# Transposes ahead of the up product in the experts, and the first dispatch's counting ahead of the barrier

### What is the reference?

```python
def _L0_ffn_ref(x, w_fc, w_proj, w_gate):           # 8 experts, top 2 per token
    router_probs = softmax(einsum('btc,ce->bte', x, w_gate))
    top_p, top_i = top_k(router_probs, 2)
    top_p = top_p / sum(top_p)
    h_all = einsum('btc,che->bthe', x, w_fc.reshape(C, H, NE))
    h = gelu(take(h_all, top_i), approximate=True)
    o_all = einsum('bthk,hce->btcke', h, w_proj.reshape(H, C, NE))
    return einsum('btck,btk->btc', take(o_all, top_i), top_p)

def _L1_ffn_ref(x, Wg, W1, b1, W2, b2):             # 3 experts, top 1 per sequence
    scores = softmax(mean(x, axis=1) @ Wg.T)
    sel = top_k(scores, 1)
    h = gelu(einsum('bth,ehf->betf', x, W1) + b1, approximate=False)
    y = einsum('betf,efh->beth', h, W2) + b2
    return einsum('beth,be->bth', y, scores * one_hot(sel, E))

h = _L0_tok_ref(x, ...)
h = h + _L0_attn_ref(_layernorm(h), ...)
h = h + _L0_ffn_ref(_layernorm(h), ...)
h = h + _L1_attn_ref(_layernorm(h), ...)
h = h + _L1_ffn_ref(_layernorm(h), ...)
```

### What does the change do?

In the experts' program of TensorE, the transposes of a tile now stand ahead of the up product of the tile before it; before, they stood behind it. The counting of the first dispatch (the picked experts as floats, the one-hot marks, the running count over them, each partition's own counts, two narrow constants, and the two matmuls that sum the counts) has become a stage of its own, `count_pairs`, whose programs stand at the end of the first part, ahead of the barrier. Its results stay in memory and PSUM for the second part. Its arrays share the room of `logits2`, which the second dispatch fills much later; an unused array `iota16` goes.

```diff
--- before.py
+++ after.py
@@ -160,7 +160,8 @@
             s.hold_inputs(m)
             with ExitStack() as both:
                 projection = project_in(nc, m, s, banks, both)
-                merge_frames(nc, dram, m, s, banks, projection, state_space(nc, dram, m, s, w, ps, projection, -(-nc.sbuf_base // 32) * 32))
+                mixing = state_space(nc, dram, m, s, w, ps, projection, -(-nc.sbuf_base // 32) * 32)
+                merge_frames(nc, dram, m, s, banks, projection, mixing, count_pairs(nc, m, s, banks, mixing))
             nc.clear_and_free_semaphores(s.semaphores)
             nc.all_engine_barrier()
         with ExitStack() as late:
@@ -242,10 +243,16 @@
         self.out_row1 = sb("out_row_by_slot", [P, T1], U32)
         self.expert1 = sb("expert1", [P, T1], I32)
         self.token1 = sb("token1", [P, T1], U32)
+        self.running = sb("running", [P, E1 + 1, 2 * TILES])
         self.logits2 = sb("logits2", [P, TILES * (P // BLK) * E2])
+
+        marks, picks = E1 * TILES, E1 * TILES + 2 * TILES
+        self.one_hot = self.logits2[:, 0:marks].bitcast(BF16).rearrange("p (e a) -> p e a", e=E1)
+        self.picked = self.logits2[:, marks:picks].rearrange("p (i k) -> p i k", k=2)
+        self.own_pairs = self.logits2[:, picks:picks + E1 // 2].bitcast(BF16)
+        self.tiles = self.logits2[:, picks + E1 // 2:picks + E1 // 2 + E1 + 1]
         self.ones16 = sb("ones16", [P, P], BF16)
         self.before16 = sb("before16", [P, P], BF16)
-        self.iota16 = sb("iota16", [P, P], F16)
         self.expert2 = sb("expert2", [P, T2], I32)
         self.token2 = sb("token2", [P, T2], U32)
         self.score_slot = sb("score_by_slot", [P, T2])
@@ -258,6 +265,7 @@
         self.w_qkv_loaded = ctx.enter_context(nc.semaphore("w_qkv_loaded"))
         self.qkv_zeroed = ctx.enter_context(nc.semaphore("qkv_zeroed"))
         self.wg_loaded = ctx.enter_context(nc.semaphore("wg_loaded"))
+        self.pairs_counted = ctx.enter_context(nc.semaphore("pairs_counted"))
         self.x1_sent = [ctx.enter_context(nc.semaphore(n)) for n in ("x1_sent_even", "x1_sent_odd")]
 
 
@@ -343,7 +351,7 @@
         return self.semaphores[-1]
 
 
-def merge_frames(nc, dram, m, s, banks, projection, mixing):
+def merge_frames(nc, dram, m, s, banks, projection, mixing, counting):
 
 
 
@@ -569,6 +577,7 @@
                 projection.chunk(pe, 0, 7)
                 projection.tensor(pe)
                 mixing.tensor(pe)
+                counting.tensor(pe)
 
             @block.scalar
             def _(act):
@@ -645,6 +654,7 @@
                 pipelined(act, TILES, [(5, norm), (5, add_normed), (6, take_u), (1, exponent), (2, take_probs), (3, take_h), (2, w_in_high), (4, row_high_part), (7, take_logits), (2, turned_w_out), (8, first_taps)], 8, straight=True)
                 act.wait_ge(o_mm, TILES)
                 projection.scalar(act)
+                counting.scalar(act)
                 mixing.scalar(act)
 
             @block.vector
@@ -749,6 +759,7 @@
                 dve.wait_ge(dt_out, TILES)
                 projection.vector(dve)
                 mixing.vector(dve)
+                counting.vector(dve)
 
             @block.gpsimd
             def _(pool):
@@ -776,6 +787,7 @@
                     nc.gpsimd.tensor_scalar(ratio[:, t.i % 4:t.i % 4 + 1], root[:, t.odd, 1:2], ve[:, t.odd, 1:2], more[:, t.odd:t.odd + 1], ALU.mult, ALU.mult).then_inc(ratio_set, 1)
 
                 pipelined(pool, TILES, [(4, roots)], 8, straight=True)
+                counting.gpsimd(pool)
                 mixing.gpsimd(pool)
 
 
@@ -1187,30 +1199,70 @@
 
         pipelined(pool, TILES + MS_TO_VAR, [(0, spread), (5, sum_squares), (6, roots)], 7, straight=True)
 
-    return Stage(tensor, scalar, gpsimd, vector, sync, w_out_gate_set=wog_set)
+    return Stage(tensor, scalar, gpsimd, vector, sync, w_out_gate_set=wog_set, logits_set=index_set)
 
 
 ROUND = 1.5 * (1 << 23)
 
 
-def pair_dispatch(nc, m, banks, ctx, room):
-
-
-
-    def sb(name, shape, dt=F32):
-        return ctx.enter_context(nc.sbuf_tensor(f"{name}_pairs", shape, dt))
-
-    def sem(name):
-        return ctx.enter_context(nc.semaphore(f"{name}_pairs"))
+def count_pairs(nc, m, s, banks, mixing):
+
+
 
     c = m.c
     cols = 2 * TILES
     last = cols - 1
-    one_hot = sb("one_hot", [P, E1, cols], BF16)
-    run = sb("running", [P, E1 + 1, cols])
-    own = sb("own_pairs", [P, E1], BF16)
+    pick, own = m.picked, m.own_pairs
+    zeroed, turned, pick_set, one_hot_set, running_set, own_set = (s.semaphore(n) for n in (
+        "counts_zeroed", "narrow_constants", "picks_set", "one_hot_set", "running_set", "own_pairs_set"))
+    flat = "p e a -> p (e a)"
+
+    def tensor(pe):
+        pe.wait_ge(turned, 2)
+        pe.wait_ge(own_set, 1)
+        nc.tensor.matmul(banks[1][:, 0:E1], m.ones16[:, :], own[:, :], start=True, stop=True).then_inc(m.pairs_counted, 1)
+        nc.tensor.matmul(banks[0][:, 0:E1], m.before16[:, :], own[:, :], start=True, stop=True).then_inc(m.pairs_counted, 1)
+
+    def scalar(act):
+        act.activation(m.ones16[:, :], c["ones"], ACT.Identity).then_inc(turned, 1)
+        act.activation(m.before16[:, :], c["before"], ACT.Identity).then_inc(turned, 1)
+
+    def gpsimd(pool):
+        nc.gpsimd.memset(m.running[:, 0, last:], 0.0).then_inc(zeroed, 1)
+        nc.gpsimd.memset(m.tiles[:, 0:1], 0.0).then_inc(zeroed, 1)
+
+    def vector(dve):
+        dve.wait_ge(mixing.logits_set, TILES)
+        nc.vector.tensor_copy(pick[:, :, :], m.pick[:, :, 0:2]).then_inc(pick_set, 1)
+        nc.vector.tensor_tensor(m.gate[:, :, 0], m.top[:, :, 1], m.top[:, :, 0], ALU.subtract)
+        dve.wait_ge(pick_set, 1)
+        nc.vector.tensor_tensor(m.one_hot[:, :, :], pick[:, :, :].rearrange("p i k -> p (i k)").unsqueeze(1).to_broadcast([P, E1, cols]),
+                                c["iota"][:, 0:E1].unsqueeze(2).to_broadcast([P, E1, cols]), ALU.is_equal).then_inc(one_hot_set, 1)
+        dve.wait_ge(one_hot_set, 1)
+        nc.vector.tensor_tensor_scan(m.running[:, 1:, :].rearrange(flat), m.one_hot[:, :, :].rearrange(flat), m.one_hot[:, :, :].rearrange(flat),
+                                     0.0, ALU.add, ALU.max).then_inc(running_set, 1)
+        dve.wait_ge(running_set, 1)
+        dve.wait_ge(zeroed, 2)
+        nc.vector.tensor_tensor(own[:, :], m.running[:, 1:, last], m.running[:, 0:E1, last], ALU.subtract).then_inc(own_set, 1)
+
+    return Stage(tensor, scalar, gpsimd, vector)
+
+
+def pair_dispatch(nc, m, banks, ctx, room):
+
+
+
+    def sb(name, shape, dt=F32):
+        return ctx.enter_context(nc.sbuf_tensor(f"{name}_pairs", shape, dt))
+
+    def sem(name):
+        return ctx.enter_context(nc.semaphore(f"{name}_pairs"))
+
+    c = m.c
+    cols = 2 * TILES
+    last = cols - 1
+    one_hot, run, tiles = m.one_hot, m.running, m.tiles
     part = sb("tiles_part", [P, E1])
-    tiles = sb("tiles", [P, E1 + 1])
     ends = sb("tile_ends", [P, E1 + 1])
     base = sb("bases", [P, 2, E1])
     place = sb("places", [P, E1, cols])
@@ -1224,11 +1276,10 @@
     ended = sb("ended", [P, T1, E1])
     expert_f = sb("tile_experts", [P, T1])
     number = sb("row_numbers", [P, 2, T1])
-    pick = sb("picked_experts", [P, TILES, 2])
-    gate_set, difference_set = sem("gate_set"), sem("difference_set")
+    gate_set = sem("gate_set")
     second_mm, rows_set = sem("second_experts_tokens_product"), sem("out_rows_set")
-    zeroed, turned, one_hot_set, step, counted, gate_exp, in_tile_set, token_in_tile_set, row_set, in_row_set, far_squared, far_set, tokens_mm, tokens_set, experts_set = (sem(n) for n in (
-        "zeroed", "narrow_constants", "one_hot_set", "step", "counted", "gate_exp", "in_tile_set", "token_in_tile_set", "row_set", "in_row_set", "squared", "last_rows_set",
+    turned, step, gate_exp, in_tile_set, token_in_tile_set, row_set, in_row_set, far_squared, far_set, tokens_mm, tokens_set, experts_set = (sem(n) for n in (
+        "narrow_constants", "step", "gate_exp", "in_tile_set", "token_in_tile_set", "row_set", "in_row_set", "squared", "last_rows_set",
         "tokens_product", "tokens_set", "experts_set"))
     flat = "p e a -> p (e a)"
     ps_before, ps_total, ps_token = banks[0][:, 0:E1], banks[1][:, 0:E1], banks[2][:, 0:T1]
@@ -1236,10 +1287,6 @@
     chunk = 8
 
     def tensor(pe):
-        pe.wait_ge(turned, 2)
-        pe.wait_ge(one_hot_set, 1)
-        nc.tensor.matmul(ps_total, m.ones16[:, :], own[:, :], start=True, stop=True).then_inc(counted, 1)
-        nc.tensor.matmul(ps_before, m.before16[:, :], own[:, :], start=True, stop=True).then_inc(counted, 1)
         pe.wait_ge(token_in_tile_set, 1)
         for a in range(cols):
             if a == cols - chunk:
@@ -1253,8 +1300,6 @@
         done.then_inc(second_mm, 1)
 
     def scalar(act):
-        act.activation(m.ones16[:, :], c["ones"], ACT.Identity).then_inc(turned, 1)
-        act.activation(m.before16[:, :], c["before"], ACT.Identity).then_inc(turned, 1)
```

(19 more changed lines are left out.)

### Where does the old version spend its time?

One profiled execution on the slowest core, in us unless ns is written; L12 is line 12 of the kernel. 1 busy time (PEld: TensorE's weight loads), 2 busy tenths in 40 slices (PEclk: granted clock), 3 DMA queues, 4 the chain that ended last, 5 costly groups with the idle time before them and its releaser, 6 DMA issues.

```text
span 561.0 us, 15458 instructions
## 1 busy us (share of the span) xinstructions
PE 500.1 (89%) x5695; PEld 449.3 (80%) x5695; DVE 360.8 (64%) x999; ACT 260.7 (46%) x771; POOL 225.8 (40%) x316
## 2 busy tenths in 40 slices
PE   8999999999897058999999999999999997999993
PEld 7677768888786058889898889898888886998993
DVE  2576579989999584555555555554357665666661
ACT  2678868695566232222222222222457642453541
POOL 1255540016786333444444444432212214444422
PEclk9999989999999669999999999999999998999998
DMA  9992000008001101131221311210733323122110
GB/s 259 244 200 42 3 0 2 0 2 336 16 30 37 35 24 36 48 84 43 80 51 44 87 44 44 43 38 31 232 112 100 92 73 84 51 67 72 58 37 21
DMA packets 32379, 40.73 MB, mean 73 GB/s; under 512 B 7121, under 2 KB 27730, under 8 KB 32306
## 3 DMA queue, kind: packets, MB, share of 16 engines
q1 hardware_dynamic: 25586, 25.39, 16.7%
q0 software_dynamic: 5760, 12.98, 8.1%
q10 hardware_dynamic: 960, 1.38, 0.9%
HBM read 29.41 MB, written 10.32 MB: 71 GB/s over the span
## 4 chain that ended last, share of the span: by engine, by line
PE 48%; issue 5%; ACT 4%; another core or an unknown queue 4%; DVE 3%; POOLq 0%; DVEq 0%; POOL 0%; ACTq 0%
PE psum L1565 20%; PE psum L1577 14%; PE psum L1547 4%; PE psum L1956 3%; PE psum L1960 2%; PE psum L137 1%; PE psum L1967 1%; ACT hidden_room L1602 1%; ACT rows_turned L1915 1%; ACT rows_turned L1592 1%; PE psum L1713 1%; DVE hidden_room L1315 1%; PE psum L1948 1%; ACT hidden_room L1604 0%
## 5 line engine op out<-in xcount | busy, mean ns | idle before, releaser
L1565 PE MATMUL psum<-rows_turned,expert_weights 64*128 64x128 f32 x2052 | 130.6, 278 | 13.2 <-ACT rows_turned L1592 9.2
L1565 PEld LDWEIGHTS psum<-rows_turned,expert_weights 64*128 64x128 f32 x2052 | 122.8, 190 | 24.5 <-issue 24.2
L1577 PE MATMUL psum<-expert_second_weights,hidden_room 64*128 64x192 f32 x1368 | 125.4, 327 | 2.2 <-issue 2.2
L1577 PEld LDWEIGHTS psum<-expert_second_weights,hidden_room 64*128 64x128 f32 x1368 | 112.1, 187 | 2.7 <-issue 2.7
L1590 ACT ACTIVATE rows_turned<-psum 128x192 f32<-128x192 f32 x57 | 18.9, 331 | 181.5 <-PE psum L1547 151.7
L1529 POOL DMA_INDIRECT y<-rows_out,out_row_by_slot x39 | 45.7, 1171 | 90.2 <-DVE rows_out L1659 90.2
L1657 DVE COPY rows_out<-psum 128x192 f32<-128x192 f32 x39 | 14.0, 358 | 74.5 <-PE psum L1577 74.5
L1522 POOL DMA_INDIRECT rows_in<-x,token x39 | 42.9, 1099 | 22.4 <-issue 11.6
L855 PE MATMUL psum<-arena 97*128 97x512 f32 (+1 forms) x192 | 49.5, 417 | 0.5 <-ACT h L600 0.5
L855 PEld LDWEIGHTS psum<-arena 97*128 97x128 f32 (+1 forms) x192 | 37.8, 200 | 9.9 <-ACT h L600 0.9
L919 DVE SCALAR_TENSOR_TENSOR conv_out<-psum,param,conv_out 128x496 f32<-128x496 f32 (+2 forms) x60 | 41.9, 715 | 3.2 <-ACT conv_out L867 1.8
(11 more groups left out here) (284 smaller groups left out, 974.3 us busy)
## 6 DMA issues: line engine op xcount, KB each, us to landing
w_proj<-in_w_proj SPq DMA_DIRECT2D x8, 576.0 KB, 7.6
sz<-in_x SPq DMA_DIRECT2D x16, 192.0 KB, 7.9
w_fc<-in_w_fc SPq DMA_DIRECT2D x4, 768.0 KB, 18.7
w<-in_w SPq DMA_DIRECT2D x3, 576.0 KB, 4.1
w_fc<-in_w_fc SPq DMA_DIRECT2D x4, 384.0 KB, 17.0
x<-xf_tile SPq DMA_DIRECT2D x16, 96.0 KB, 1.6
expert_rows<-y SPq DMA_DIRECT2D x8, 192.0 KB, 4.1
hidden_room<-y SPq DMA_DIRECT2D x8, 192.0 KB, 4.6
```

What stands on the lines that cost most here:

```text
L1565: done = nc.tensor.matmul(ps_h[t.odd][half][:, ch, :], w_now[at, t.odd, first:first + P], xt[at, t.odd, block, :], start=block == 0 and ch ...
L1577: done = nc.tensor.matmul(ps_y[half], hid[at, t.odd, ch, :], w_down_now[at, t.odd, ch * D:(ch + 1) * D], start=ch == 0, stop=ch == HC - 1)
```

### How fast was the old version?

| what | us |
|---|---|
| time, median of 3 runs | 558.98 (557.87 to 562.82) |
| the profiled execution's own time | 562.9 |
| span of the profiled execution | 561.0 |
| TensorE matmuls busy (share of the span) | 500.1 (89%) |
| VectorE busy | 360.8 (64%) |
| ScalarE busy | 260.7 (46%) |
| GpSimd busy | 225.8 (40%) |
| L1565 (up product), matmuls busy, and idle before them | 130.6, and 13.2 |
| L1577 (down product), matmuls busy, and idle before them | 125.4, and 2.2 |

### What happened to the run time?

Run time went down by 4.1%.

| | before | after |
|---|---|---|
| time, median | 559.75 us (557.87 to 562.82) | 536.93 us (536.61 to 545.34) |
| ratio of times | 1 | 0.9585 (95% interval 0.9529 to 0.9642) |
| the profiled execution's own time, and its span | 562.9 and 561.0 us | 536.62 and 534.8 us |
| TensorE matmuls busy | 500.1 us (89%) | 487.5 us (91%) |

The medians are 22.8 us apart, the spans of the two traces 26.2 us. Up product, transposes and down product are L1601, L1583 and L1613 now (L1565, L1547 and L1577 before); the copies of the transposes are L1626 and L1628.

What follows compares the result with a forecast made beforehand. TensorE was taken to set the pace in both expert stages. First experts 15.0, second experts 4.2, stage start -1, counting +1: 19 us of 559 less; forecast 540.5 us, between 536 and 549 us.

Steps and rivals of the forecast that it cites:

- The waits it built on: TensorE, expert stages: each up product waits for ScalarE's copy of its transposes, only one down product between; 4.67 against 4.20 us.
- All waits for the copy go, and both stages run at 4.20 us a tile: Expert stages: an up product more, over 2 us, covers the copy; first experts 32 x (4.67 - 4.20) = 15.0 us less.
- Second experts, eight slow tiles, 4.2 us less: Second experts, 490.95 to 528.75 us: eight tiles of 4.73 us each go to 4.20 us, 4.2 us less.
- The start of the second stage costs 1 us: Stage start: first up product now also waits for the second tile's rows; in the second stage 1 us more.
- The counting: 2 us less behind the barrier, 1 us back ahead of it: VectorE at the barrier: about 2 us leave the chain behind it, about 1 us returns ahead; roughly 1 us less.
- Why the copy came late: Expert stages: copy begins after the transposes, near the down product's end; slower case: transposes' signal late while GpSimd issues gathers.
- The strongest way to be slower: Experts: up product's signal late, down product waits for gelu, half a microsecond on 57 tiles; about 566 us; slower by over 1%: 0.03.

### Why was the prediction right?

The prediction was 540.5 us (536 to 549), 18.5 us under the 558.98 us it started from. Measured were 536.93 us against 559.75 us, 22.8 us less, and when it was measured again 540.91 us against 561.21 us, 20.3 us less. The waits it built on were the right ones, and two smaller terms were off; both came out better for the change than it said.

**The main cause** is the order of TensorE's work in the experts. With that one line changed and nothing else, the kernel took 540.83 us against 561.21 us on the same chip, as little as with both changes. The idle time ahead of the up products, 13.2 us, went to 0.0, and the first experts ran at 4.20 us a tile where they had needed 4.67 us. Point by point:

- *All waits for the copy go, and both stages run at 4.20 us a tile; first experts 32 x 0.47 = 15.0 us less.* It held: the same 32 tiles took 134.46 us instead of 149.48 us.
- *Second experts, eight slow tiles, 4.2 us less.* It held: 33.67 us instead of 37.80 us, 4.1 us less. From the third up product to the end of the kernel it was 4.5 us less (82.98 to 78.47 us), and 78.5 us came again in every trace with the new order.
- *The start of the second stage costs 1 us, and the first stage's start nothing.* This step missed. Between the trace of the kernel before and the first one of the changed kernel the second experts, start and all, became 7.2 us shorter (99.60 to 92.41 us), not 3.2 us. Putting the old order back in the one step in question made the first experts 0.8 to 1.0 us longer (176.22 us against 175.40 and 175.23 us) and left the second experts at 93.80 us, where the changed kernel had 92.41 and 93.81 us. So the start gains 1 us in the first stage and shows nothing above the spread in the second. Part of the 7.2 us is luck of the two traces and no gain of the change: up to the third up product the stage took 16.62 us before and 13.94 us in the changed kernel's first trace, but 15.35 us in its second, 15.48 and 16.59 us with the new order alone, and 15.02 us in the old order with the counting moved. Of this 1.6 us is the clock: the slowest product there ran at a granted clock of 0.56 and took 3.91 us in the kernel before; in the changed kernel's first trace it took 2.3 us at 1.00, in its second 3.06 us at 0.72.
- *The counting: 2 us less behind the barrier, 1 us back ahead of it.* The first half held, 1.87 us. The second was sized too high: 0.2 us (from the last copy of ScalarE to VectorE's start behind the barrier it was 1.93 us and is 2.12 us), because the counting runs beside those last copies: the last copy ends at 187.58 us, the counting's last operation on VectorE at 187.86 us and its matmuls at 188.20 us. With the counting moved alone the kernel took 559.17 us against 561.15 us, ratio 0.9976 (0.9938 to 1.0014): a gain of about 1.7 us in the traces (1.87 less 0.19 us) that the times cannot resolve, since the part ahead of the barrier alone differs by up to 2.4 us between traces of the same code.
- *Why the copy came late.* The prediction's sum rests on the order: one down product between the transposes and their use was too little. Only where it asked what could go wrong did it name the gathers as what delays the copy. The order is half of it. A copy of both halves takes 0.55 us (333.67 to 334.21 us), a down product 2.0 us. With the gathers of the first experts, from the seventh tile on, taken from GpSimd and made plain loads of the same size by SyncE (which leaves the routing of those rows out), the old order too ran at 4.19 us a tile, and the time fell from 561.15 to 546.3 us. The copy waits for the signal of the transposes. In the old order it started 1.3 to 1.5 us behind them in 31 tiles one after another, and 0.26 to 0.52 us behind the end of GpSimd's gather instruction. By the program the gather stands behind the scatter of the tile just finished, so a late copy also sets the time of the next gather, and the pace can hold itself at 4.67 us; that last part is read from the order of the work and was not tried. The new order leaves the gathers as they are. In the first experts it moves the transposes to a point of the step where the gather is over (gather done at 323.45 us, transposes at 323.46 us, copy at 323.93 us). In both stages it puts an up product and a down product between the transposes and the first product that needs their copy, and this is what covers the copy when it is late all the same, as in the second experts (below).
- *The strongest way to be slower* was that the up product's own signal would be late, so that the down product waits for gelu. The idle time ahead of the down products stayed at 2.2 us, so it did not happen: in the tile looked at, gelu begins 0.5 us behind the up product (321.75 to 322.27 us), with the next tile's up product still between it and its use. The prediction's 566 us for this case does not add up either: half a microsecond on 57 tiles is 28.5 us, which gives 569 us on top of the forecast and 587 us on top of the kernel before.

What stays open is how the gather makes the copy late. It is not simply that GpSimd is in a gather: at the first tile of each stage of the kernel before, where TensorE had been idle ahead of the transposes, the copy started 0.03 us behind them in the middle of a gather (208.64 us, gather from 208.12 to 209.64 us), and in five tiles it started 0.3 to 0.5 us ahead of the gather's end, 1.1 to 1.3 us late. A delay of 1 us and more in front of an idle ScalarE was seen only where both came together, transposes right behind an up product and a gather at that time, and the plain loads take away the second. A shorter one is left in the new order, where the transposes stand behind a down product. In eight tiles of the second experts one after another (copies from 478.06 to 507.92 us) the gather ends close to the end of the transposes, and the copy starts 0.45 to 0.8 us behind the transposes and 0.43 to 0.53 us behind the gather. One of them:

```profile
497.90 1.09 POOL L1558 DMA_INDIRECT rows_in<-y,token  x1 [0.30 <-issue]
498.28 0.38 PE L1583 MATMUL psum<-const,rows_twice 64*128 64x64 f32 x6
499.42 0.33 ACT L1626 ACTIVATE rows_turned<-psum 128x192 f32<-128x192 f32 x1 [1.22 <-PE psum L1583]
```

No product waits for this copy: the idle time ahead of the up products is 0.0. So a copy that keeps to the end of the gather is not bound to the product ahead of the transposes; how far it falls behind the transposes follows from when the gather ends. Whether it is the instruction on GpSimd or the traffic of its queue that matters was not tried.

The ends of matmuls have to be read with care here. The Trainium skill, "Perfetto Trace Analysis", section "Tensor Engine Instruction (MATMUL, LD_WEIGHTS)", says that the end of a matmul in a profile is an estimate, and that the semaphore is sent only when PSUM has acknowledged the bytes and then still has to spread. By that, part of the 1.4 us may be work that the estimate leaves out. The traces show that it is no constant part: from the estimated end to the copy it is 0.03 us in one tile and 1.4 us in another. The Trainium skill, "DMA: Bandwidth & Descriptors", section "SWDGE vs HWDGE vs iDMA", has a plain transfer issued by SyncE or ScalarE and an irregular one by GpSimd, whose cores compute its descriptors. The runs agree: the plain loads ran from SyncE, and a gather held GpSimd for 1.1 us on average (42.9 us for 39).

### What carries over to other kernels?

In a software pipeline of several engines, what a producer hands over should be issued so early in the step that at least one whole product of another tile lies between the copy's normal end and its use; a chain that fits on paper (0.55 us of copy behind 2.0 us of product) can still be late by a signal. When a wait's releaser starts late though its own inputs look done, compare its start with the ends of all other engines' instructions, tile by tile: a steady distance (0.3 us behind GpSimd's gather) names what to take away in the next experiment. Work that is moved ahead of a barrier can run beside the last work of the other engines: here it took 1.87 us off the path behind the barrier and put 0.2 us on ahead of it, since it ended only 0.6 us behind ScalarE's last copy.

### What did the runs show of the hardware?

- TensorE's signal reached ScalarE 1.4 us behind the end that the profile shows for the transposes, and 0.3 us behind the end of the GpSimd gather that was running then, where the transposes stood right behind an up product; with only a scatter (1.18 us) near, it was 0.41 us behind the transposes and 0.25 us behind the scatter. VectorE may have seen the same: at the second tile of the second experts of the kernel before its copy of later rows, which by the program waits for the same transposes (ended 469.87 us) and for the rows themselves, began at 471.55 us, ScalarE's at 471.42 us; the profile names no engine of this core as what ended either wait.
- With the new order the tile's time is 4.20 us, that of an up product, the transposes and a down product with no idle time between them; the granted clock was 1.00 over the first experts both in the kernel before (209 to 391 us) and in the changed one (205 to 372 us), so none of the gain there is the clock's.
- The first product of the second experts took 2.28, 3.06 or 3.91 us (granted clock 1.00, 0.72 and 0.56) in runs of kernels with the same code there: whether it falls into a stretch at 1.2 GHz after the waits for the first rows differs from run to run.
